# Two-layer graph network: the second layer's edges sorted in two parts, with a longer gather ring and four classes

**Trace summary.** One profiled execution on the slowest core, in us unless ns is written; L12 is line 12 of the kernel. 1 busy time (PEld: TensorE's weight loads), 2 busy tenths in 40 slices (PEclk: granted clock), 3 DMA queues, 4 the chain that ended last, 5 costly groups with the idle time before them and its releaser, 6 DMA issues.

```text
span 1202.1 us, 14868 instructions
## 1 busy us (share of the span) xinstructions
PE 984.5 (82%) x3817; PEld 521.3 (43%) x3817; DVE 789.4 (66%) x2213; ACT 474.7 (39%) x1362; POOL 823.8 (69%) x814
## 2 busy tenths in 40 slices
PE   4876747977770699999997999899999987777777
PEld 2443324543330367677764444444444433223323
DVE  7895659965659899999996344355555554344443
ACT  8443413643420088888881433343322111111112
POOL 0077757877777767777773477377777777777772
PEclk9688877998985789999998999999999999998999
DMA  4343432444342233444431899512121221212122
GB/s 102 116 145 107 140 95 71 134 119 126 104 107 77 77 115 115 140 119 127 135 104 40 259 283 291 186 51 53 51 54 51 53 52 52 53 51 53 50 53 75
DMA packets 53203, 125.81 MB, mean 105 GB/s; under 512 B 15968, under 2 KB 26833, under 8 KB 52745
## 3 DMA queue, kind: packets, MB, share of 16 engines
q0 software_dynamic: 32480, 66.55, 20.8%
q1 hardware_dynamic: 19873, 55.94, 14.7%
q10 hardware_dynamic: 770, 2.37, 0.6%
HBM read 70.59 MB, written 54.20 MB: 104 GB/s over the span
## 4 chain that ended last, share of the span: by engine, by line
DVE 23%; POOL 18%; PE 18%; issue 6%; DMA 2%; ACT 1%; SPq 1%; POOLq 0%; DVEq 0%; ACTq 0%
POOL gathered L507 18%; PE ps L1216 10%; DVE scratch L915 8%; PE ps L1307 4%; DVE node_hot L992 3%; DVE place_val_a L910 3%; DVE place_hot L905 2%; DMA z_table<-spare 2%; DVE spare L815 1%; PE ps L1167 1%; SPq L454 1%; ACT spare L593 1%; DVE spare L1093 1%; PE ps L1221 1%; PE ps L1287 0%
## 5 line engine op out<-in xcount | busy, mean ns | idle before, releaser
L507 POOL DMA_INDIRECT gathered<-h_table,row_of x416 | 444.3, 1068 | 197.9 <-issue 120.0
L507 POOL DMA_INDIRECT gathered<-z_table,row_of x391 | 377.7, 966 | 161.1 <-issue 115.8
L1216 PE MATMUL ps<-node_hot,scratch 128*128 128x506 f32 x822 | 368.1, 605 | 50.8 <-ACT scratch L657 50.8
L992 DVE TENSOR_SCALAR node_hot<-iota_f,key_of 128x506 f32<-128x506 f32 x411 | 211.1, 515 | 210.4 <-PE ps L1216 210.3
L1221 PE MATMUL ps<-node_hot,gathered 128*128 128x506 bf16 (+1 forms) x1248 | 241.3, 347 | 69.8 <-DMA gathered<-h_table,row_of 46.5
L1216 PEld LDWEIGHTS ps<-node_hot,scratch 128*128 128x128 f32 x822 | 156.7, 194 | 261.6 <-issue 261.6
L657 ACT COPY scratch<-gathered 128x128 f32 x411 | 99.9, 295 | 320.8 <-SPq L467 244.6
L581 ACT ACTIVATE place_val_b<-place_hot,code_b 125x128 f16<-125x128 f16 x400 | 173.9, 520 | 113.2 <-DVE place_hot L905 113.2
L1221 PEld LDWEIGHTS ps<-node_hot,gathered 128*128 128x128 bf16 x1248 | 125.4, 103 | 172.3 <-issue 105.8
L573 ACT ACTIVATE scratch<-scratch,code_b 125x208 f16<-125x208 f16 (+1 forms) x328 | 114.4, 430 | 176.8 <-DVE scratch L930 176.8
L1187 PE MATMUL ps<-scratch,place_val_a 125*128 125x411 f16 x400 | 139.0, 347 | 2.3 <-DVE scratch L915 2.2
(11 more groups left out here) (219 smaller groups left out, 559.6 us busy)
## 6 DMA issues: line engine op xcount, KB each, us to landing
z_table<-spare SPq DMA_DIRECT2D x50, 448.0 KB
z_table<-zeros_z SPq DMA_DIRECT2D x23, 896.0 KB
gathered<-h_table,row_of POOLq DMA_INDIRECT x416, 2.7
gathered<-z_table,row_of POOLq DMA_INDIRECT x391, 2.5
z_table<-spare SPq DMA_DIRECT2D x50, 52.0 KB
z_table<-zeros_z SPq DMA_DIRECT2D x23, 104.0 KB
h_table<-gathered SPq DMA_DIRECT2D x1, 1092.0 KB
w_table<-spare SPq DMA_DIRECT2D x2, 512.0 KB, 7.6
```

The costliest lines, as they stand in the source:

```text
L507: pool.indirect_dma_start(place[0:n, :] if s == LAST else place.rearrange("p j d -> p (j d)"), None, z_table if s == LAST else h_table, ba ...
L992: V.tensor_scalar(node_hot_of[s][:, k % HOTS[s], :], (iota_f if s == LAST else iota_h)[:, 0:WIDE[s]], key_of[s][:, k:k + 1], None, ALU.is_ ...
L1216: last = T.matmul(psf[:, bass.ds(offs[i], WIDE[s])], stage[:, k % STAGES, :], node_hot_of[s][:, k % HOTS[s], :], start=False, stop=False, ...
```

**Starting point.**

- time, median of 3: 1199.99 us
- the profiled execution's own time: 1203.95 us
- its span: 1202.1 us
- mean granted TensorE clock: 0.926 of full speed
- TensorE busy: 984.5 us (82%)
- GpSimd busy: 823.8 us (69%)
- VectorE busy: 789.4 us (66%)
- ScalarE busy: 474.7 us (39%)

**Task.**

```python
h = relu(layernorm(x))                                  # x: 3125 nodes x 128
neigh = segment_sum(h[src], dst, 3125)                  # 50,000 edges
x = x + relu(relu(((1 + eps) * h + neigh) @ W1 + b1) @ W2 + b2)
h = relu(layernorm(x))
weights = einsum('rb,bio->rio', coefficients, bases)    # 16 relations
out = h @ w_self.T
out[src[e]] += h[dst[e]] @ weights[edge_type[e]]        # for every edge e
x = x + out
```

**Change tried.** Layer two's edges are sorted in two parts: 240 columns (EARLY, four classes with bounds 2, 6 and 15) and 160 columns (LATE, two classes with a bound at 12). Both are ranked in layer one, LATE after the first six groups of the last part. EARLY's 30 batches run beside groups 6 to 46 of layer one's last part. LATE's 20 batches run beside the first 24 groups of EARLY in layer two. The ring has 20 groups (100 places), over memory that held the place tiles. The staging tile moves into `spare`; VectorE waits for all of z to be stored before the first group of layer two, since LATE's place tiles lie over z's staging.

```diff
-SORTS = [(0, 0, 72, 4, 4, 13), (0, 72, 128, 4, 4, 11), (0, 200, 200, 2, 4, 26), (1, 0, 400, 4, 5, 6)]
-CLASS_TILES = (2, 9)
+SORTS = [(0, 0, 72, 4, 4, 13), (0, 72, 128, 4, 4, 11), (0, 200, 200, 2, 4, 26), (1, 0, 240, 4, 5, 6), (1, 240, 160, 4, 5, 6)]
+EARLY, LATE = 3, 4
+CLASS_TILES = (2, 6, 15)
+CLASSES_OF = [(), (), (), CLASS_TILES, (12,)]
...
-RING_L = (13, 15)
+RING_L = (13, 20)
...
-BESIDE = [(0, 0), (0, 19), (0, 31), (0, 47)]
+RANK_GROUPS = 6
+BESIDE = [(0, 0), (0, 19), (0, 31), (RANK_GROUPS, 47), (0, 24)]
+STAGE_LEAD = 4
...
-        place_hot = sb("place_hot", [EP, BATCH_BUFS, P, BATCH], F16)
-        place_val_a = sb("place_val_a", [EP, BATCH_BUFS, P, BATCH], F16)
-        place_val_b = sb("place_val_b", [EP, BATCH_BUFS, BATCH, P], F16)
+        place_of = [place_tiles(gathered[:, FETCH_0:FETCH_0 + 3 * PLACE])] * LATE + [place_tiles(spare[:, 0:3 * PLACE])]
...
-        stage = scratch[:, 0:STAGES * D].rearrange("p (k d) -> p k d", d=D)
+        stage = spare[:, Z_BUFS * Z_HALF:Z_BUFS * Z_HALF + STAGES * D].rearrange("p (k d) -> p k d", d=D)
...
# GpSimd, layer two
+            pool.wait_ge(nhot_used, CHUNKS_BEFORE[EARLY])
+            for g in range(DENSE_GROUPS):
+                if g < RING_L[1]:
+                    part = pool.value_load(part_of[0:1, g:g + 1], min_val=1, max_val=CLASSES)
+                    pool.wait_ge(z_parts, part)
...
+                else:
+                    if g == RING_L[1]:
                         pool.wait_ge(z_parts, CLASSES)
+                    pool.wait_ge(staged, staged_before(g))
...
# ScalarE, layer two
             act.wait_ge(self_added, 13)
+            for g in range(STAGE_LEAD):
+                stage_rows(EARLY, g)
+            for g in range(BESIDE[LATE][1]):
+                batches_alone(LATE, sort_batch, *batches_after(LATE, g))
+                stage_rows(EARLY, g + STAGE_LEAD)
+            for g in range(BESIDE[LATE][1] + STAGE_LEAD, GROUPS[EARLY]):
+                stage_rows(EARLY, g)
+            for g in range(GROUPS[LATE]):
+                stage_rows(LATE, g)
...
# VectorE, layer one's last part
+            rank_place(EARLY)
+            dve.wait_ge(nhot_used, CHUNKS_BEFORE[EARLY - 1])
+            for g in range(RANK_GROUPS):
+                node_hots(EARLY - 1, g)
+            rank_count(LATE)
+            rank_place(LATE)
+            groups_beside(EARLY - 1, node_hots, sort_batch)
+            read_sorted(EARLY)
+            decode(EARLY)
...
# VectorE, layer two
-            groups_rest(LAST, node_hots)
+            all_z_stored(dve)
+            groups_beside(EARLY, node_hots, sort_batch)
+            read_sorted(LATE)
+            decode(LATE)
+            for g in range(BESIDE[LATE][1], BESIDE[LATE][1] + 2):
+                node_hots(EARLY, g)
+            add_class_base(LATE)
...
+            groups_rest(LATE, node_hots)
...
# TensorE, layer two
-            groups_rest(LAST, add_up)
+            groups_beside(EARLY, add_up, sort_batch)
+            rows_beside(EARLY)
+            groups_rest(LATE, add_up)
```

More of the change, by code:

```diff
@@ L38 @@
 CLASSES = len(CLASS_TILES) + 1
-BUCKETS = PAIRS[:LAST] + [PAIRS[LAST] * CLASSES]
+BUCKETS = [pairs * (len(tiles) + 1) for pairs, tiles in zip(PAIRS, CLASSES_OF)]
 TILE_ROWS = NP * 16
-CLASS_BASE = [TILE_ROWS * t for t in (0,) + CLASS_TILES]
+CLASS_WIDTH = [[b - a for a, b in zip((0,) + tiles, tiles)] for tiles in CLASSES_OF]
 WIDE = [2 * NP if tiles == 2 else 2 * NP + 2 * 128 for tiles in QUAD]
@@ L50 @@
 WIDEST = max(CHUNKS)
[L51 to L57, removed]
+DENSE_OF = [0, 0, 0] + [-(-EP * COLS[s] // P) for s in (EARLY, LATE)]
+DENSE_BEFORE = [0, 0, 0, 0, DENSE_OF[EARLY]]
+DENSE = sum(DENSE_OF)
+assert DENSE_OF[EARLY] % GROUP[EARLY] == 0
+DENSE_GROUPS = -(-DENSE // GROUP[EARLY])
+for s_ in (EARLY, LATE):
+    assert CHUNKS[s_] == DENSE_OF[s_] + BUCKETS[s_] - 1
+    assert max(b - a for a, b in zip((0,) + CLASSES_OF[s_], CLASSES_OF[s_] + (TILES,))) * TILE_ROWS << LOW_BITS[s_] < 1 << 24
+NQ_OF = [-(-chunks // P) for chunks in CHUNKS]
+NQ = NQ_OF[EARLY]
+PAIRS_BEFORE = [0, 0, 0, 0, CHUNKS[EARLY]]
 STAGES = 30
@@ L60 @@
 GROW = [-(-group // 4) * 4 for group in GROUP]
-RING_L = (13, 15)
-SLOTS_L = (GROUP[0], GROUP[LAST])
-assert GROUP[:LAST] == [GROUP[0]] * LAST
-GROUPS_L = (sum(GROUPS[:LAST]), GROUPS[LAST])
+RING_L = (13, 20)
+SLOTS_L = (GROUP[0], GROUP[EARLY])
+assert GROUP[:EARLY] == [GROUP[0]] * EARLY and GROUP[LATE] == GROUP[EARLY]
+GROUPS_L0 = sum(GROUPS[:EARLY])
 RING_SLOTS = RING_L[1] * SLOTS_L[1]
-SLOT_MUL, GROUP_MUL, MOD_SHIFT = 874, 13108, 16
-assert all(c * SLOT_MUL >> MOD_SHIFT == c // RING_SLOTS and c * GROUP_MUL >> MOD_SHIFT == c // SLOTS_L[1] for c in range(NQ * P))
+SLOT_MUL, GROUP_MUL, MOD_SHIFT = 656, 13108, 16
+assert all(c * SLOT_MUL >> MOD_SHIFT == c // RING_SLOTS and c * GROUP_MUL >> MOD_SHIFT == c // SLOTS_L[1] for c in range(DENSE + P))
 LEAST_LAG = 4
@@ L146, in build @@
         row_i = sb("row_i", [EP, EC], I32)
-        scratch = sb("scratch", [P, max(max(b * c for b, c in zip(BUCKETS, COLS)), BATCH_BUFS * BATCH * WIDEST) // 2], F32)
+        scratch = sb("scratch", [P, max(max(b * c for b, c in zip(BUCKETS, COLS)) // 2, BATCH_BUFS * BATCH * WIDEST // 2, TILES * NP)], F32)
         member_flat = scratch[0:EP, :].bitcast(BF16)
@@ L151, in build @@
         zeros_z = sb("zeros_z", [NP, 1, N_REL * D // 2], F32)
-        spare = sb("spare", [P, max(BUCKETS[LAST] * EC, Z_BUFS * Z_HALF + TILES * NP + BT * NP + BT * D)], F32)
+        spare = sb("spare", [P, max(max(b * c for b, c in zip(BUCKETS, COLS)), Z_BUFS * Z_HALF + TILES * NP + BT * NP + BT * D)], F32)
         spot_i = sb("spot_i", [EP, EC], I32)
@@ L346, in members @@
             return range(g * GROUP[s], min((g + 1) * GROUP[s], CHUNKS[s]))
[L348 to L354, removed]
         def ring_group(s, g):
-            return (GROUPS_BEFORE[s] + g if s < LAST else g) % RING_L[s == LAST]
-        def ends_layer(s, g):
-            return s >= LAST - 1 and g == fetch_groups(s) - 1
+            return (GROUPS_BEFORE[s] + g) % RING_L[0]
@@ L364, in gathered_by, with ends_first @@
+        def ends_first(s, g):
+            return s == EARLY - 1 and g == GROUPS[s] - 1
         def gathered_by(s, g):
[L366 to L372, removed]
-            if gg < 0:
[L374 to L378, removed]
-            return CHUNKS_BEFORE[t] + members(t, gg - GROUPS_BEFORE[t])[-1] + 1
@@ L381, in lag_of, with used_before @@
[L381 to L385, removed]
+            gg = GROUPS_BEFORE[s] + g
+            same = [(t, h) for t in range(EARLY) for h in range(GROUPS[t])][:gg + 1]
+            return sum(16 * len(members(t, h)) for n, (t, h) in enumerate(same) if n % RING_L[0] == gg % RING_L[0])
+        def used_before(s, g):
+            gg = GROUPS_BEFORE[s] + g
+            gg -= min(RING_L[0], max(LEAST_LAG, (GROUPS_L0 - gg) // 2))
+            if gg < 0:
+                return 0
+            t = max(t for t in range(EARLY) if GROUPS_BEFORE[t] <= gg)
+            return CHUNKS_BEFORE[t] + members(t, gg - GROUPS_BEFORE[t])[-1] + 1
@@ new lines, in fetched, with ends_second, fetched_by, staged_before @@
+        def fetched(g):
+            return range(g * GROUP[EARLY], min((g + 1) * GROUP[EARLY], DENSE))
+        def ends_second(g):
+            return g == DENSE_GROUPS - 1
+        def fetched_by(g):
+            return sum(16 * len(fetched(h)) for h in range(g + 1) if h % RING_L[1] == g % RING_L[1])
+        def staged_before(g):
+            def last_pair(k, later):
+                s = LATE if k >= DENSE_OF[EARLY] else EARLY
+                return PAIRS_BEFORE[s] + min(CHUNKS[s], k - DENSE_BEFORE[s] + 1 + later * (BUCKETS[s] - 1))
+            lag = min(RING_L[1], max(LEAST_LAG + 1, (DENSE_GROUPS - g) // 2))
+            return max(last_pair(fetched(g - RING_L[1])[-1], 1), last_pair(fetched(g - lag)[-1], 0))
@@ L393, in groups_beside @@
         def groups_beside(s, group_work, sort_batch):
-            for g in range(BESIDE[s + 1][1]):
+            for g in range(BESIDE[s + 1][0], BESIDE[s + 1][1]):
                 group_work(s, g)
@@ L403, in groups_rest, with all_z_stored @@
                 group_work(s, g)
+        def all_z_stored(engine):
+            for q in range(Z_BUFS):
+                engine.wait_ge(z_stored[q], 32 * (-(-(2 * TILES - q) // Z_BUFS)))
         block = ctx.enter_context(nc.Block())
@@ L461, in _ @@
             for g in range(DENSE_GROUPS):
-                if ends_layer(LAST, g):
-                    for i, _ in enumerate(fetched(LAST, g)):
+                if ends_second(g):
+                    for i, _ in enumerate(fetched(g)):
                         sp.wait_ge(got_last[1][i], 16)
                 else:
-                    sp.wait_ge(got[1][ring_group(LAST, g)], gathered_by(LAST, g))
+                    sp.wait_ge(got[1][g % RING_L[1]], fetched_by(g))
                 sp.sem_inc(landed, 1)
@@ L483, in _ @@
             pool.wait_ge(h_stored, 64)
-            for s in range(NSORT):
```

(182 more changed lines are left out.)

184 lines of the change are left out of this document (73 added, 111 removed).

**Outcome.** The kernel now needs 0.51% more time.

The changed kernel takes 1211.3 us (median of 15 runs, 1203.06 to 1217.42), the kernel before in the same session 1203.73 us (15 runs). The ratio is 1.0051 with a 95% interval of 1.0029 to 1.0074: slower by about 6 us. The profiled execution took 1205.0 us with a span of 1203.2 us, near the fast end of the 15, so the pair of traces (spans 1202.1 and 1203.2 us) shows only 1.1 us of the difference. The pair is used here for where the time went, the ratios for how much.

A forecast was written before the change was run, and what follows sets the result against it. TensorE and layer two's gathers were to end together, TensorE slightly later: from about 757 us, 368 us of chunks, 40 of batches and some 12 of waits and sums end near 1177; 10 more give 1187 us, 8 in 10 between 1166 and 1207.

The forecast's parts named there:

- The end of layer one: Layer one's last part becomes bound by its gathers alone; at most 20 us to win, 16 us counted off its end.
- The ranking of the second sort part in layer one: In layer one, the second ranking takes a few us of the gain back.
- The z phase: Between layer one and layer two, it keeps its length; its end moves from 773 to about 757 us.
- The waits for stored classes of z: In layer two's gathers, the classes give a few us back; the gathers could still end some 25 us earlier.
- The gather ring of 100 places instead of 75: In layer two, the longer ring takes away most of the 17.7 us of gather waits for ScalarE.
- The second sort beside layer two: On TensorE in layer two, 20 batches at about 2 us add 40 us; TensorE ends with the gathers, slightly later.
- The way to the other side: Batches cost 3 us instead of 2, layer one gains only 8 us, TensorE binds throughout: 1215 us; slower given 0.17.

**Why the prediction was wrong.**

The forecast was 1187 us, 1% faster; measured were 1211.3 us, 0.5% slower than the kernel before. Main cause: **the first sort part's classes were taken to hold edges in proportion to their tiles, and they do not, so that the gathers that now started 29.5 us earlier waited 31.0 us for tiles of z.** With the class bounds alone moved from 2, 6, 15 to 4, 7, 12 these waits fell to 1.3 us, and the kernel took 1190.6 us, 21 us less by the ratios.

- **The end of layer one, taken as 16 us earlier.** Right in mechanism, too small in size. Its last gather started 26.6 us earlier (643.6 to 617.0), and its last product ended 29.4 us earlier (649.5 to 620.1). The last part became bound by its gathers: their mean fell from 1085 to 987 ns and the waits for TensorE from 12.5 to 3.0 us. The ranking of the second sort part in layer one, priced at a few us, cost next to nothing, since GpSimd waited 3.7 us for TensorE in the whole of that part. In the seven profiled executions that share layer one's code the last gather lay between 612.1 and 625.6 us, so this gain itself varies by 13 us.
- **The z phase, taken to keep its length.** Right: from the end of layer one's last product to layer two's first chunk it is 124 us in both (649.5 to 773.4, 620.1 to 744.4).
- **The waits for stored classes of z, taken to cost "a few us".** This is the step that failed. I had sized the classes by their tiles, 2, 4 and 9 of 25, and had not counted the edges of each. The edges lie sorted by `dst`, and each partition's 240 first columns hold mostly tiles in the middle, so that the classes end after 680 and 2911 edges and not after 2400 and 7200: one group of gathers and four. Two waits followed, 10.6 and 20.2 us.
- **The gather ring of 100 places instead of 75, taken to remove most of 17.7 us of waits for ScalarE.** The wait did fall to 1.5 us, but not because of the ring: with the ring alone put back to 75 places the time was the same (ratio to the kernel before 1.0053 against 1.0051). With bounds 4, 7, 12 the same step back cost 1.0%, some 12 us. So the ring pays only where the classes let the gathers run.
- **The second sort beside layer two, taken as 40 us of TensorE that would end level with the gathers.** Wrong engine, and a second step that failed. The 40 us were too much: a batch held TensorE for 1.2 us and not 2, some 24 us in all. TensorE worked off its lag by about 1000 us and then had idle time (135 of 170 us busy from 1000 to 1170 us), waiting for rows. The cost went over GpSimd, which I left out here though I had used the same effect in layer one. Without those batches layer two's gathers took 380.0 us in all and not 393.2, and the kernel was 14 us faster; with VectorE's share of them alone it was not faster at all (1.0127 against 1.0051).
- **The way to the other side** that I named, 1215 us through batches that cost TensorE 3 us each and a gain of only 8 us in layer one, is near the measured 1211.3 by luck: a batch cost 1.2 us and layer one gained more, and the time came from waits and stretch on GpSimd.

The sum of the chain of gathers in the two traces: -29.5 (start) +31.0 (classes) -16.2 (waits for ScalarE) +15.5 (stretch and one more gather) +0.9 (gaps) = +1.7 us. Without the second part's batches and with bounds 4, 7, 12 both losses are gone and the kernel takes 1176.3 us. That the measured difference is 6 us and not 1 is not explained by the pair of traces; the one after fell near the fast end of its 15 runs.

**What to carry to other kernels.**

When work waits for parts of a table, size each part from the data that will be asked for and in the order in which it is asked, not from the part's share of the table: splitting a sorted input by columns changes that share. An earlier start is worth only what the next gate lets through, so put the new start time against the time of every gate behind it, and measure a longer buffer together with the gate that fills it. Ask also of each engine that work is moved beside what it does to the one that binds: here a part of a sort, moved beside GpSimd's gathers, made these 13.2 us longer in all, through VectorE's share of it.

**What the runs showed of the hardware.**

A gather issued by GpSimd was held up by single operations of VectorE, as the timeline with VectorE's share of the second part's sort batches alone shows: 0.94 us beside short one-hots, 1.23 us beside 506-column float32 ones that follow each other without a gap, and 1.78 us when two 1024-element TENSOR_TENSORs with both inputs in SBUF ran over it, ending 0.1 us after the second. Without any of these batches, where the 506-column ones come singly, gathers took 0.94 to 1.00 us (765 to 785 us). Which resource the two engines share no run isolates. The Trainium skill's page "SBUF — State Buffer", section "Who interferes with whom", says that a VectorE instruction with two SBUF inputs contends with a GpSimd instruction that reads SBUF; the trace agrees for a gather, whose row numbers lie in SBUF, with 1.78 against 0.94 us. The same section infers, from a probe in which `tensor_tensor` did not stall a DMA, that descriptor generation does not contend with it; for these gathers the measurement decides, since all 20 that ran beside such a pair took 1.35 to 1.78 us.

The stretch is large in sum: from 746 to 895 us, GpSimd issued 106 gathers with all engines' batches, 116 with none and 100 with VectorE's alone. With ScalarE's and TensorE's share taken out the gathers were slower (mean 1101 to 1200 ns), and VectorE was busier in that stretch (123.0 to 127.6 us); that the closer packing is the reason is argued and not shown.
